# Order of the first steps in a hybrid state-space layer on 8 cores: fillers and first turn ahead of the step-size table products

**Profiler page.** One profiled execution on the slowest core, in us unless ns is written; L12 is line 12 of the kernel. 1 busy time (PEld: TensorE's weight loads), 2 busy tenths in 40 slices (PEclk: granted clock), 3 DMA queues, 4 the chain that ended last, 5 costly groups with the idle time before them and its releaser, 6 DMA issues.

```text
span 111.3 us, 2296 instructions; the slowest of 8 cores (108.8 to 111.3 us)
## 1 busy us (share of the span) xinstructions
PE 101.7 (91%) x849; PEld 91.0 (82%) x849; DVE 77.9 (70%) x235; ACT 54.8 (49%) x129; POOL 34.6 (31%) x69
## 2 busy tenths in 40 slices
PE   0759999999999999999999899999999969999991
PEld 0409899998998986788979689899989968789990
DVE  0259689979898999993175865699536784567962
ACT  0408369972661997305424434998034001179900
POOL 6983072879900802204200340014140001200320
PEclk9999999999999999999999999999999999999999
DMA  2975998300000000000000000000000000000001
GB/s 49 98 147 151 267 296 312 125 6 3 3 0 6 0 0 0 0 6 0 0 0 6 0 0 0 0 9 0 0 0 0 6 0 0 0 0 0 6 0 47
DMA packets 2255, 4.29 MB, mean 39 GB/s; under 512 B 538, under 2 KB 1218, under 8 KB 2116
## 3 DMA queue, kind: packets, MB, share of 16 engines
q1 hardware_dynamic: 1936, 4.04, 14.0%
q10 hardware_dynamic: 308, 0.11, 0.4%
HBM read 4.01 MB, written 0.13 MB: 37 GB/s over the span
## 4 chain that ended last, share of the span: by engine, by line
PE 69%; DVE 17%; DMA 6%; issue 3%; ACT 1%; ACTq 0%; DVEq 0%
PE stateEven L1295 8%; PE convB L1188 7%; DMA cols<-in_cols 6%; PE convA L1188 6%; PE small L1551 3%; PE stateOdd L1551 3%; DVE xc L887 3%; PE convC L1188 3%; PE convC L1452 2%; PE stateEven L1268 2%; PE small L1220 2%; PE stateOdd L1188 2%; PE convA L1303 2%; PE small L1183 1%; DVE xc L884 1%
## 5 line engine op out<-in xcount | busy, mean ns | idle before, releaser
L376 POOL TENSOR_TENSOR lr<-lv,minus_half 128x1 f32<-128x1 f32 (+1 forms) x10 | 7.5, 755 | 19.7 <-DVE lv L1003 15.6
L1295 PE MATMUL stateEven<-WxT 128*128 128x256 f32 x59 | 9.2, 296 | 0.0
L496 POOL TENSOR_SCALAR xc<-xc 128x512 f32<-128x512 f32 x4 | 3.3, 814 | 18.4 <-ACT xc L694 18.4
L1295 PEld LDWEIGHTS stateEven<-WxT 128*128 128x128 f32 x59 | 7.8, 193 | 0.2
L757 DVE BATCH_NORM_STATS2 bst<-x 128x6 f32<-128x128 f32 x16 | 3.5, 280 | 6.3 <-DMA x<-in_x 6.3
L1188 PE MATMUL convA<-WxT,hT 128*128 128x256 f32 x48 | 7.8, 293 | 0.0
L1188 PEld LDWEIGHTS convA<-WxT,hT 128*128 128x128 f32 x48 | 6.4, 189 | 0.0
L1074 DVE TENSOR_TENSOR xc<-xc,xs 128x512 f32<-128x512 f32 (+1 forms) x10 | 5.7, 583 | 0.3
L1188 PE MATMUL convB<-WxT,hT 128*128 128x256 f32 x36 | 5.5, 295 | 0.0
L1329 PE MATMUL convB<-xs,ones_r 1*128 1x512 f32 x2 | 2.0, 1122 | 3.4 <-DMA xs<-in_taps 3.4
L1551 PE MATMUL small<-wdn,xc 128*128 128x128 f32 x32 | 4.9, 275 | 0.0
(11 more groups left out here) (347 smaller groups left out, 307.4 us busy)
## 6 DMA issues: line engine op xcount, KB each, us to landing
x<-in_x SPq DMA_DIRECT2D x4, 256.0 KB, 8.3
gu_raw<-in_gu SPq DMA_DIRECT2D x1, 1024.0 KB, 13.6
wzbc<-in_wzbc SPq DMA_DIRECT2D x1, 640.0 KB, 13.7
wdn<-in_dn SPq DMA_DIRECT2D x1, 512.0 KB, 10.0
attw<-in_att SPq DMA_DIRECT2D x1, 256.0 KB, 7.1
wx<-in_wx SPq DMA_DIRECT2D x1, 128.0 KB, 7.1
conv_bias<-in_bias SPq DMA_DIRECT2D x1, 128.0 KB, 9.4
WoT<-in_wo SPq DMA_DIRECT2D x1, 128.0 KB, 11.6
```

The source lines that it names most:

```text
L376: pool.tensor_tensor(dst, src, minus_half[:, 0:n], ALU.pow).then_inc(done[1], 1)
L496: pool.tensor_scalar(up[:, e, :], up[:, e, :], GLU_LIMIT + 1.0, 1.0 - GLU_LIMIT, ALU.min, ALU.max).then_inc(clip_ready, 1)
L1295: pe.matmul(where[:, 0:rows.shape[1]], weights, rows, start=True, stop=True)
```

**Old kernel.**

| what | value |
|---|---|
| median of 3 runs | 113.27 us (113.14 to 113.95) |
| the profiled execution's own time | 113.05 us |
| its span in the trace, slowest core | 111.3 us (cores 108.8 to 111.3) |
| TensorE products, busy | 101.7 us (91%) |
| VectorE, busy | 77.9 us (70%) |
| ScalarE, busy | 54.8 us (49%) |
| GpSimd, busy | 34.6 us (31%) |
| chain that ended last | TensorE 69%, VectorE 17%, DMA 6%, issue 3% |
| granted TensorE clock | 1.0 on all cores |

**Reference program.**

```python
h = _rms(_layernorm(x), g_in)
proj = h @ W_in.T
x = proj[..., o1:o2]
dt_raw = proj[..., o4:]
xc = conv_general_dilated(xt, conv_w, ...)          # 4 taps, causal
x = silu(xc + conv_b)
dt = dt_raw @ W_dt.T + b_dt
dt_h = softplus(dt.reshape(B, S, N_HEADS, HEAD_DIM).mean(-1))
logA = dt_h * A
```

**Patch.** On TensorE, the fillers and the turn of group 0 stand in front of the products of the step-size table, which no longer wait in front of them for the column table; the mean of the step-size bias is made together with the mean of W_dt and no longer behind the table product. On ScalarE, the copy of `Wm` stands behind the rounding of group 0's own half, followed by the rounding of the other half of the taps, ahead of the rounding of group 1. The copy of the convolution's bias row (`brow`) stands behind the copy `hown`.

```diff
             act.preload_act_table_set("natural_log_exp_and_others")
 
-            act.wait_ge(wm_psum, 1)
-            copy(Wm[:, :], pS[0:H, 0:H], wm_made)
-            act.wait_ge(bias_in, 16)
-            act.wait_ge(heads_zero, 2)
-
-            copy(brow[0:1, 0:DI], bias[:, 0:DI], brow_hi)
...
             act.wait_ge(hT_psum, 1)
             act.wait_ge(col_in, 16)
             copy(hP[:, HI, PAD, :], pT[0][:, :], h0_hi, col("gin"))
+            act.wait_ge(wm_psum, 1)
+            copy(Wm[:, :], pS[0:H, 0:H], wm_made)
+            rounded_taps(0)
...
             rounded(1)
-            rounded_taps(0)
             act.wait_ge(wc_psum, 1)
             act.activation(Wc[:, HI, :], pS[:, H:2 * H], ACT.Copy)
             copy(bm[:, :], pS[:, 2 * H:3 * H], wc_hi)
 
             act.wait_ge(h0_lo, 2)
             copy(hown[:, :], pT[0][:, TOK:], hown_ready, col("gin"))
+            act.wait_ge(bias_in, 16)
+            act.wait_ge(heads_zero, 2)
+
+            copy(brow[0:1, 0:DI], bias[:, 0:DI], brow_hi)
...
+            pe.wait_ge(ident_made, 1)
+            keep_busy(7, ident[:, :], ident[:, :])
+            turn(0)
             pe.wait_ge(col_in, 16)
             n = H // KI
             wdt = col("wdt").rearrange("p (k r) -> p k r", k=KI)
             for k in range(KI):
-                ins = pe.matmul(pS[0:H, k * n:(k + 1) * n], wdt[:, k, :], headmean[:, :], start=True, stop=True)
-            ins.then_inc(wm_psum, 1)
-            pe.wait_ge(ident_made, 1)
-            keep_busy(7, ident[:, :], ident[:, :])
-            turn(0)
-            turn(1)
-            pe.wait_ge(dt_in, 16)
-            pe.wait_ge(wm_made, 1)
-            pe.matmul(pS[:, H:2 * H], win_dt[:, :], Wm[:, :], start=True, stop=True)
+                pe.matmul(pS[0:H, k * n:(k + 1) * n], wdt[:, k, :], headmean[:, :], start=True, stop=True)
             for k in range(KI):
                 at = COLS["bdt"][0] + k
                 ins = pe.matmul(pS[:, 2 * H + k * n:2 * H + (k + 1) * n], cols[:, at:at + 1].to_broadcast([P, P]),
                                 headmean[:, :], start=True, stop=True)
-            ins.then_inc(wc_psum, 1)
+            ins.then_inc(wm_psum, 1)
+            turn(1)
+            pe.wait_ge(dt_in, 16)
+            pe.wait_ge(wm_made, 1)
+            pe.matmul(pS[:, H:2 * H], win_dt[:, :], Wm[:, :], start=True, stop=True).then_inc(wc_psum, 1)
             first_tile()
```

**Estimate beforehand.** The prediction took a start-up relay to bound the kernel where the change acts: the first tile about 0.8 us sooner, 0.4 given back through GpSimd's chain, summing to minus 0.4 to minus 0.8 us, so 112.7 us (112.0 to 113.5).

**Outcome.** Slower: a run takes 0.96% more time than it did.

| | before | changed |
|---|---|---|
| median of 7 runs each | 113.36 us | 114.58 us |
| ratio (95% interval) | 1 | 1.0096 (1.0061 to 1.0130) |
| the profiled execution's own time | 113.05 us | 114.48 us |
| its span, slowest core | 111.3 us | 112.8 us |
| spans of the 8 cores | 108.8 to 111.3 us | 110.4 to 112.8 us |

The change made the kernel 1.0% slower.

What follows compares the result with a forecast made beforehand.

Steps and rivals of the forecast that it cites:

- The fillers start near 7.1 us and the first turn near 10.5: TensorE's start-up: without its 1.4 us table wait, fillers end near 10.45 us; first turn moves from about 11.9 to 10.5 us.
- The second turn hangs on VectorE, so the first tile starts about 0.8 us sooner: Second turn needs VectorE's tiles, ready at 12.06 us; it ends near 13.0, not 13.79; first tile 0.8 us sooner, up to 1.2.
- The step that failed: TensorE before the first tile: 3.35 us of fillers delay the first turn; starting them sooner moves it, later products' speed unchanged.
- The bias copy gives back 0.4 us through GpSimd's rate products: ScalarE's 0.41 us copy precedes work releasing GpSimd's rate products; that chain to TensorE's second difference product gains only 0.4 us.
- The way to the other side: TensorE's clock rises later, first twelve convolution products at half speed, bias copy costs 0.4 us: 114.4 us; slower chance 0.10.

**Why the prediction was wrong.**

Predicted were 112.7 us (112.0 to 113.5), a small gain; measured 114.58 us, 1.0% slower. The main cause: with TensorE's steps in the new order, it runs the first convolution tiles at its lower clock level. On the slowest core the first tile's twelve products took 2.90 us against 1.83, and the third tile's streak came 1.71 us later although the first tile began within 0.1 us of where it did. Core 3, whose loads were the same in both kernels (VectorE's tiles ready at 10.33 us), began its first tile at 12.70 us against 12.75 and its third at 18.00 against 16.76. 7 of 8 cores had a slow first tile (over 2.2 us for the twelve products), 1 of 8 before, and 6 of 8 when the changed kernel was measured again. With ScalarE's new order alone, and TensorE's order put back, it was 1 of 8.

ScalarE's order is not free either. With it alone the kernel took 1.0021 (0.9969 to 1.0072) of the time before, but the median span of a core was 111.3 us against 110.8. Its trace shows a wait of up to 0.48 us for the copy of `Wm`, which the changed kernel does not have. How the 1.0% divides between the two engines is not settled by the times.

- *"The fillers start near 7.1 us and the first turn near 10.5":* right in kind. The fillers began at 6.43 and the first turn at 10.79 instead of 11.88. ScalarE's scaling ended at 10.74 us and not at 10.05, as this core's first `x` tiles came 1.14 us later than in the execution that the prediction was read from; so TensorE waited 1.00 us for it.
- *"The second turn hangs on VectorE, so the first tile starts about 0.8 us sooner":* wrong. VectorE's tiles were ready at 11.38 us, but the second turn began at 12.89 (12.73 before): the small products of the step size, moved between the two turns, took 0.25 and 1.02 us there, at the lower level. The sum put them at nothing. The first tile began at 14.81 us, before at 14.72.
- *The step that failed:* the sum priced the fillers as 3.35 us of work in the way and moved them as such, with the products behind them at the speed they had before. That term, put at nothing, measured 1.2 to 1.8 us: from the start of the first tile to the third tile's streak, seven cores took 5.20 to 5.76 us and the eighth 3.88, and in the kernel before seven of eight took 3.91 to 4.02. The fillers do set that speed: with the kernel before run without them, all 8 cores had a slow first tile. On the slowest core the old order let them run right up to the turns, and the bias products filled the wait ahead of the first tile; in the new order they were over at 9.78 us there, and a hole, small products and a second wait followed. Which of these keeps the clock down, or brings it down, is not shown: core 7 had a hole of 1.05 us, and its turns still ran at full speed (0.66 us), and core 4 had the same wait ahead of the tile as core 3, 0.59 us, and kept its clock.
- *"The bias copy gives back 0.4 us through GpSimd's rate products":* right, and 0.33 us in size, as the kernel with ScalarE's order alone shows (9.47 us from the third tile to the second difference product, before 9.14). On the slowest core of the changed kernel it is hidden behind TensorE's own delay: GpSimd was done at 28.09 us, TensorE came at 29.23.
- *The way to the other side,* named with 114.4 us, is what happened in kind: the twelve products ran at the lower level, on three cores because the clock had not risen yet, on four because it fell again behind the turns. That its number comes near is in part luck, as 0.4 us of it was the bias copy, which is hidden on the slowest core. It had a chance of 0.10, and the profile before gave reason for more: the old fillers ended at 8.73 + 3.35 = 12.08 us right at the turns, and nothing in the sum asked what TensorE would do in the hole that the earlier fillers leave.

How far each move on TensorE bears the loss is not settled. With the fillers tied to the table again, or the bias products put back, 6 of 8 cores still had a slow first tile; with both undone, 4 of 8 (in an execution of 118.0 us), and the median span of a core was 111.6 us against 112.25 for the change and 110.7 before. More fillers (nine, and two ahead of the tile) cut the slow tiles to 2 of 8 and brought the median span of a core to 110.85 us, against 110.8 before on that chip; but the kernel stayed at 1.0124 (1.0048 to 1.0200), because its slowest core was one of those two in the profiled execution. The one core of the changed kernel with a first tile at full speed was no sooner than the cores before (99.1 us from VectorE's tiles to its end, before 98.1 to 99.2 on seven cores), so on this one core there was no gain beneath the clock either.

The Trainium skill, "TensorE: Matmul & The Clock Gate", section "What's actually happening", states that "the default state is throttled, and activity releases the throttle". The run without the fillers agrees: all eight cores took 2.91 us for the twelve products of the first tile.

**What to carry to other kernels.**

Fillers that start sooner are not free: before moving them, follow TensorE from their end to the first dense product, count the waits and the small products between, and price the dense products at both levels of the clock. Here tying the fillers to their old load was not enough while small products stood between the turns, and a larger fixed number of fillers held the speed on six cores and missed it on two. With the time set by the slowest of eight cores, look at the durations of one marked group of products and at the spans on all of them, not only at the core of the page.

**What the runs showed of the hardware.**

The granted clock read 1.00 on the changed kernel's core 1 while 7 products ran per microsecond in place of 10 or 11; it read 0.50 on core 3 only after the clock had been up there. So in these traces a clock that had not yet risen was not to be seen in that column, and durations of like products had to tell it. The Trainium skill, "TensorE: Matmul & The Clock Gate", section "Seeing it yourself", warns that the trace's events of this kind have been "observed to be unreliable"; core 1, with 7 products per microsecond at a reading of 1.00, is such a case.

The moment at which the level changed also differed between the cores of one execution: in the kernel before, the four passes of the first turn took 0.66 us on core 0 and 1.06 us on core 1, each right behind the same fourteen filler passes.
